# Quarter loads for the last five groups, 128-lane end pieces, and a reordered tail

**Profile.** How to read it: one execution, slowest core, us unless ns; L and a number is a source line. 1 busy time by engine, 2 the same in 40 slices (tenths; PEclk the granted TensorE clock), 3 DMA queues, 4 the chain that set the end, 5 groups by cost and what they waited for, 6 DMA issues and landing times.

```text
span 167.6 us, 2555 instructions
## 1 busy us (share of the span) xinstructions
PE 157.5 (94%) x376; PEld 62.7 (37%) x376; DVE 127.9 (76%) x136; ACT 118.4 (71%) x767; POOL 50.1 (30%) x55
## 2 busy tenths in 40 slices
PE   7699999999799999999999999999999999999860
PEld 7444444434233343333333334433334333333320
DVE  0068788887678888778888778888878888877792
ACT  3066788867857876677777677788677878668662
POOL 3013223422222343222343222234322234322230
PEclk9999999999999999999999999999999999999997
DMA  4999999999999999999999999999999999999700
GB/s 132 290 290 290 290 291 290 290 290 291 292 272 296 289 292 288 291 288 292 288 290 290 292 286 286 288 291 290 290 290 290 288 290 290 292 291 286 139 0 2
DMA packets 89560, 44.81 MB, mean 267 GB/s; under 512 B 2257, under 2 KB 89553, under 8 KB 89553
## 3 DMA queue, kind: packets, MB, share of 16 engines
q1 hardware_dynamic: 89401, 44.71, 110.8%
q10 hardware_dynamic: 152, 0.02, 0.1%
HBM read 44.71 MB, written 0.01 MB: 267 GB/s over the span
## 4 chain that ended last, share of the span: by engine, by line
issue 59%; POOL 22%; PE 11%; DMA 3%; DVE 2%; POOLq 1%; ACTq 1%; DVEq 0%
POOL products L168 22%; PE y L189 10%; DMA w_lanes<-in_L_rec_W_dram 3%; DVE products L241 1%; POOLq L177 1%; DVE end_products L286 1%; ACTq L317 1%; DVE lane_sums L257 0%; DVE lane_sums L245 0%; POOLq L174 0%; PE end_totals L232 0%; DVE weights L263 0%; DVE end_logits L297 0%; DVE logits L292 0%; DVEq L262 0%
## 5 line engine op out<-in xcount | busy, mean ns | idle before, releaser
L189 PE MATMUL y<-x_ring,weights 120*120 120x512 f32 x336 | 150.6, 607 | 3.5 <-DMA x_ring<-in_r_x_dram 2.1
L304 ACT ACTIVATE products<-products 120x128 f32<-120x128 f32 x378 | 111.2, 295 | 42.4 <-DVE products L241 42.4
L241 DVE TENSOR_TENSOR products<-y,x_ring 120x1024 f32<-120x1024 f32 x84 | 102.9, 1225 | 30.3 <-PE y L189 29.1
L189 PEld LDWEIGHTS y<-x_ring,weights 120*120 120x120 f32 x336 | 55.9, 182 | 93.0 <-issue 46.4
L168 POOL TENSOR_TENSOR products<-products 120x448 f32<-120x448 f32 x42 | 47.7, 1136 | 111.9 <-DVE products L241 111.9
L304 ACT ACTIVATION_READ_ACCUMULATOR products<-products (+1 forms) x378 | 70.6, 187 | 0.0
L245 DVE TENSOR_REDUCE lane_sums<-products 120x448 f32 (+1 forms) x42 | 25.6, 609 | 0.1
L212 PE MATMUL y<-zeros 120*120 120x128 f32 x20 | 4.2, 397 | 1.1 <-DVE zeros L260 1.1
L212 PEld LDWEIGHTS y<-zeros 120*120 120x120 f32 x20 | 4.0, 298 | 1.1 <-DVE zeros L260 1.1
L263 DVE TENSOR_TENSOR weights<-w_lanes,mask 120x120 f32<-120x120 f32 x1 | 0.3, 284 | 5.3 <-DMA w_lanes<-in_L_rec_W_dram 5.3
L206 PEld LDWEIGHTS totals<-batch_ones,lane_sums 120*96 120x96 f32 x12 | 2.0, 163 | 3.1 <-issue 3.1
(11 more groups left out here) (14 smaller groups left out, 2.4 us busy)
## 6 DMA issues: line engine op xcount, KB each, us to landing
x_ring<-in_r_x_dram SPq DMA_DIRECT2D x84, 512.0 KB, 7.3
x_end<-in_r_x_dram SPq DMA_DIRECT2D x2, 240.0 KB, 6.5
x_end<-in_r_x_dram SPq DMA_DIRECT2D x1, 120.0 KB, 4.2
w_lanes<-in_L_rec_W_dram ACTq DMA_DIRECT2D x3, 6.2 KB
x_end<-in_r_x_dram SPq DMA_DIRECT2D x1, 40.0 KB, 4.9
out_dram<-logits SPq DMA_DIRECT2D x1, 6.8 KB
out_dram<-end_logits SPq DMA_DIRECT2D x1, 1.2 KB
out_dram<-end_logits ACTq DMA_DIRECT2D x1, 0.0 KB
```

The source lines that it names most:

```text
L189: return nc.tensor.matmul(into, weights[:, :], moving, start=True, stop=True)
L241: nc.vector.tensor_tensor(products[:, g % PRODS, a:b, :], y[:, (g * STEPS + k) % BUFS, :, :], x_ring[0:LANES, g % RING, a:b, :], ALU.mult) ...
L304: last = nc.scalar.activation(prods[:, j, :], prods[:, j, :], ACT.Copy, accum_out=lane_sums[:, bass.ds(first_sum + j * apart, 1)])
```

**Old kernel.**

| What | Value |
|---|---|
| time, median of 3 runs | 169.72 us (169.64 to 170.02) |
| the profiled execution | 169.33 us, its span 167.6 us |
| busy share of the span | PE 94%, DVE 76%, ACT 71%, POOL 30% |
| DMA traffic | 44.81 MB, 267 GB/s over the span, near 290 in most slices |
| mean of one multiply of half a group, L241 | 1225 ns |
| mean of one sum of 7 halved triples on DVE, L245 | 609 ns |
| mean of one halving of 7 triples on POOL, L168 | 1136 ns |
| multiplies of the end pieces, L286 | 676, 682 and 541 ns |
| SPq waiting for DVE (waits) | 52.6 us in total, the longest 1.8 |

**Reference program.**

```python
def _L0_rec_ref(x, W):          # x (2048, 40, 128), W (40, 40)
    F = x.shape[1]
    mask = jnp.triu(jnp.ones((F, F), dtype=x.dtype), k=1)
    gram = jnp.einsum('bfd,bgd->bfg', x, x)
    logit = jnp.einsum('bfg,fg->b', gram, W * mask)
    return logit[:, None]
```

**Patch.** The last five groups are loaded by four DMAs of four triples each instead of two of eight, and TensorE waits before each quarter. The end's eleven triples are dealt out to three pieces with a stride of three (piece i takes triples i, i+3, ...), so that each can be loaded on 128 lanes. VectorE's sum of a group stands between the two multiplies of the next group. The last group's seven triples are halved twice by GpSimd, and the sum of them and one sum of four end triples come after all multiplies. Finished sums become logits in five chunks of eight groups (640 triples), stored together and copied before the last group's multiply; 42 triples and the left-over batches come in the last product.

```diff
-    FIRST = RING
+    FIRST = RING - 1
     ROUNDS = (TRIPLES // G - FIRST) // RING
-    GROUPS = FIRST + ROUNDS * RING
-    END = TRIPLES - GROUPS * G
-    ENDW = END + 1
+    FINAL = FIRST + ROUNDS * RING
+    GROUPS = FINAL + 1
+    QUARTERED = GROUPS - 5
+    END = GROUPS * G
+    APART = 3
+    ENDS = [len(range(i, TRIPLES + 1 - END, APART)) for i in range(APART)]
+    REST_PIECE = (TRIPLES - END) % APART
+    LAST_PIECE = APART - 1
     HEADS = [(a, a + PIECE) for a in range(0, G, PIECE)]
-    ENDS = [(a, min(a + PIECE, ENDW)) for a in range(0, ENDW, PIECE)]
-    END_ON_ACT = [2] * (len(ENDS) - 1) + [1]
-    SHARED = [i for i, (a, b) in enumerate(ENDS) if END_ON_ACT[i] < b - a]
+    END_ON_ACT = [3, 2, 2]
+    END_ON_DVE = APART * 2 + 1
-    BULK = GROUPS * G
-    CHUNK_GROUPS = 6
+    CHUNK_GROUPS = 8
     CHUNK = CHUNK_GROUPS * G
-    EARLY = GROUPS // CHUNK_GROUPS - 1
+    EARLY = GROUPS // CHUNK_GROUPS
     LAST = SUMS - EARLY * CHUNK
...
+    def wide(first, triples):
+        rows = x_rows[first * LANES:(first + 2 * triples) * LANES, :]
+        return rows.rearrange("(g p) d -> p g d", p=2 * LANES)[0:ALL_LANES, :, :]
+    def end_piece(i):
+        triples = ENDS[i] - (i == REST_PIECE)
+        apart = APART * LANES
+        first = (END + i) * LANES - (apart - ALL_LANES)
+        rows = x_rows[first:first + triples * apart, :]
+        return rows.rearrange("(g p) d -> p g d", p=apart)[apart - ALL_LANES:apart, :, :]
+    def first_triple(g):
+        return g // 2 * TURN + g % 2
+    def quarters(g):
+        size = PIECE if g >= QUARTERED else STEP
+        return [(a, a + size, a // PIECE) for a in range(0, G, size)]
+    def times_loaded(g, quarter):
+        return g // RING + 1 if quarter * PIECE % STEP == 0 else 1
...
-        x_end = sb("x_end", [LANES, ENDW, D])
+        x_end = sb("x_end", [ALL_LANES, PIECE, APART, D])
         products = sb("products", [LANES, PRODS, G, D])
-        end_products = sb("end_products", [LANES, ENDW, D])
+        end_products = sb("end_products", [LANES, PIECE, APART, D])
         lane_sums = sb("lane_sums", [LANES, SUMS])
...
-            def load(slot, turn, odd):
-                first_row = (turn * TURN + odd) * LANES
-                rows = x_rows[first_row:first_row + TURN * LANES, :]
-                by_lane = rows.rearrange("(g p) d -> p g d", p=2 * LANES)
-                for k in range(STEPS):
-                    sp.dma_start(x_ring[:, slot, k * STEP:(k + 1) * STEP, :],
-                                 by_lane[0:ALL_LANES, k * STEP:(k + 1) * STEP, :])\
-                      .then_inc(x_loaded[slot][k], 16)
             for g in range(GROUPS):
                 if g >= RING:
                     sp.wait_ge(multiplied, (g - RING + 1) * STEPS)
-                load(g % RING, g // 2, g % 2)
-            for i, (a, b) in enumerate(ENDS):
-                b = min(b, END)
-                sp.dma_start(x_end[:, a:b, :], x_triples[:, GROUPS * G + a:GROUPS * G + b, :])\
-                  .then_inc(end_loaded[i], 16)
+                for a, b, q in quarters(g):
+                    sp.dma_start(x_ring[:, g % RING, a:b, :], wide(first_triple(g) + 2 * a, b - a))\
+                      .then_inc(x_loaded[g % RING][q], 16)
             sp.wait_ge(end_cleared, 1)
-            sp.dma_start(x_end[0:REST * F, END, :], x_rest).then_inc(end_loaded[-1], 16)
+            for i in range(APART):
+                triples = ENDS[i] - (i == REST_PIECE)
+                sp.dma_start(x_end[:, 0:triples, i, :], end_piece(i)).then_inc(end_loaded[i], 16)
+                if i == REST_PIECE:
+                    sp.dma_start(x_end[0:REST * F, triples, i, :], x_rest).then_inc(end_loaded[i], 16)
             sp.wait_ge(logits_ready, 1)
             sp.dma_start(out[0:EARLY * CHUNK * K, :].rearrange("(c p k) o -> p c (k o)", c=EARLY, k=K),
                          logits[:, :, :]).then_inc(stored, 16)
-            sp.wait_ge(logits_ready, 2)
+            sp.wait_ge(end_logits_ready, 1)
...
-            def halve(prods):
-                return nc.gpsimd.tensor_tensor(prods[:, :, 0:D // 2], prods[:, :, 0:D // 2], prods[:, :, D // 2:D],
-                                               ALU.add)
+            def halve(prods, width=D):
+                left, right = prods[:, :, 0:width // 2], prods[:, :, width // 2:width]
+                return nc.gpsimd.tensor_tensor(left, left, right, ALU.add)
             for g in range(FIRST):
                 pool.wait_ge(multiplied, (g + 1) * STEPS)
@@ -177,10 +200,10 @@
                     pool.wait_ge(multiplied, (r * RING + g + 1) * STEPS)
                     halve(products[:, g % PRODS, ON_ACT:G, :]).then_inc(halved, 1)
-            for i in SHARED[:-1]:
-                a, b = ENDS[i][0] + END_ON_ACT[i], ENDS[i][1]
-                pool.wait_ge(end_multiplied, i + 1)
-                halve(end_products[:, a:b, :]).then_inc(end_halved, 1)
+            pool.wait_ge(multiplied, GROUPS * STEPS)
+            halve(products[:, FINAL % PRODS, ON_ACT:G, :]).then_inc(halved, 1)
+            pool.wait_ge(halved, GROUPS)
+            halve(products[:, FINAL % PRODS, ON_ACT:G, :], D // 2).then_inc(quartered, 1)
...
-            def group(g):
-                for a, b in HEADS:
-                    step = g * STEPS + a // STEP
-                    if a % STEP == 0:
-                        pe.wait_ge(x_loaded[g % RING][a // STEP], 16 * (g // RING + 1))
-                    if a % STEP == 0 and step >= BUFS:
-                        pe.wait_ge(multiplied, step - BUFS + 1)
-                    last = columns(y[:, step % BUFS, a % STEP:a % STEP + PIECE, :], x_ring[0:LANES, g % RING, a:b, :])
-                    if b % STEP == 0:
-                        last.then_inc(y_ready, 1)
+            def step(g, k):
+                for a in range(k * STEP, (k + 1) * STEP, PIECE):
+                    q = a // PIECE
+                    if q in [loaded for _, _, loaded in quarters(g)]:
+                        pe.wait_ge(x_loaded[g % RING][q], 16 * times_loaded(g, q))
+                    if a % STEP == 0 and g * STEPS + k >= BUFS:
+                        pe.wait_ge(multiplied, g * STEPS + k - BUFS + 1)
+                    last = columns(y[:, (g * STEPS + k) % BUFS, a % STEP:a % STEP + PIECE, :],
+                                   x_ring[0:LANES, g % RING, a:a + PIECE, :])
+                last.then_inc(y_ready, 1)
             def chunk_totals(c):
                 pe.wait_ge(act_summed, (c + 1) * CHUNK_GROUPS)
@@ -213,49 +236,37 @@
             pe.wait_ge(weights_ready, 1)
             pe.wait_ge(ones_ready, 1)
             for g in range(GROUPS):
-                group(g)
-                done, lag = divmod(g - CHUNK_GROUPS - 2, CHUNK_GROUPS)
-                if lag == 0 and 0 <= done < EARLY:
+                for k in range(STEPS):
+                    step(g, k)
+                done, lag = divmod(g + 1 - CHUNK_GROUPS, CHUNK_GROUPS)
+                if 0 <= done < EARLY and lag == (1 if done == EARLY - 1 else 2):
                     sums = chunk_totals(done)
                     if done == EARLY - 1:
                         sums.then_inc(totals_ready, 1)
-            for i, (a, b) in enumerate(ENDS):
-                pe.wait_ge(end_loaded[i], 16 if b <= END else 32)
+            for i in range(APART):
+                pe.wait_ge(end_loaded[i], 32 if i == REST_PIECE else 16)
                 pe.wait_ge(multiplied, GROUPS * STEPS + i - BUFS + 1)
-                columns(y_end[i], x_end[:, a:b, :]).then_inc(end_y_ready, 1)
+                columns(y_end[i], x_end[0:LANES, 0:ENDS[i], i, :]).then_inc(end_y_ready, 1)
             pe.wait_ge(act_summed, GROUPS)
             pe.wait_ge(dve_summed, GROUPS)
-            pe.wait_ge(end_act_summed, len(ENDS))
-            pe.wait_ge(end_dve_summed, len(SHARED))
+            pe.wait_ge(end_act_summed, APART)
+            pe.wait_ge(end_dve_summed, 1)
             nc.tensor.matmul(end_totals[:, :], lane_sums[:, EARLY * CHUNK:SUMS], batch_ones[:, :],
-                             start=True, stop=True).then_inc(totals_ready, 1)
+                             start=True, stop=True).then_inc(end_totals_ready, 1)
...
-            def multiply(g, ready_before):
-                for k in range(STEPS):
-                    a, b = k * STEP, (k + 1) * STEP
-                    dve.wait_ge(y_ready, ready_before + k + 1)
-                    nc.vector.tensor_tensor(products[:, g % PRODS, a:b, :], y[:, (g * STEPS + k) % BUFS, :, :],
-                                            x_ring[0:LANES, g % RING, a:b, :], ALU.mult).then_inc(multiplied, 1)
+            def multiply(g, k, ready_before):
+                a, b = k * STEP, (k + 1) * STEP
+                dve.wait_ge(y_ready, ready_before + k + 1)
+                nc.vector.tensor_tensor(products[:, g % PRODS, a:b, :], y[:, (g * STEPS + k) % BUFS, :, :],
+                                        x_ring[0:LANES, g % RING, a:b, :], ALU.mult).then_inc(multiplied, 1)
```

(90 more changed lines are left out.)

**After the run.** Run time went down by 1.3%.

The changed kernel takes 167.48 us (median of 6 runs, 167.12 to 168.09) against 169.79 us of the kernel before in the same rounds (median of 6, 169.29 to 170.21): a ratio of 0.9872, 95% interval 0.9849 to 0.9895, or 2.2 us less by the ratio. The profiled executions took 169.33 us before (span 167.6) and 167.12 us after (span 165.4).

A forecast was written before the change was run, and what follows sets the result against it. The prediction took the load stream to bound the kernel until its last landings, then TensorE's products and VectorE's tail. Terms 0.2 + 0.9 + 0.7 + 0.1 - 0.3 = 1.6 us off 169.72 gave 168.1 us, between 167.4 and 169.1.

The forecast's parts named there:

- Quarters: At the last landing: TensorE has half the last step done, leaving about 0.9 us instead of 1.8; 0.9 us off.
- Wide end pieces: Load stream's end: the landing hardly moves, but wider end pieces make the bytes behind it flow faster; 0.2 us off.
- Totals ahead of the last group: TensorE's queue just before the last group: the fifth chunk's totals wait for a sum; about 0.3 us may be added.
- VectorE's tail: VectorE from the last half group's multiply on: 4.2 us with small gaps instead of 4.94; 0.7 us off.
- The store: Last store at the kernel's end: 42 instead of 106 lanes gives at most 0.1 us off.
- The strongest rival: SyncE's load issues: a fixed part per quarter, ten extra issues starve the stream, about 171 us; chance of slower 0.08.

**Why the prediction was right, and where its terms were not.**

The forecast was a faster kernel by 1.6 us, at 168.1, between 167.4 and 169.1; measured were 2.2 to 2.3 us less, 167.48 against 169.79. The direction and the two places (last landings, tail) were right. The time lies only 0.08 us inside the lower end of the range, and the sum came out as near as it did by terms that erred in both directions, which is luck.

**Main cause.** The largest part of the gain is in the loads at the end: the last half group's multiply starts 1.17 us earlier (159.48 to 158.31). With both load changes undone (halves, and end pieces on 120 lanes) and all else kept, it started at 159.85 and the kernel took 168.38 us instead of 167.48: 0.9 us by the medians, 0.8 by the ratios. When loads land is recorded in the trace, and the landings say how the 1.17 us come about (all in us, from one execution each; differences are taken before rounding):

| Kernel | last landing of the last group but one | last landing of the last group (the ring's last) | between them | start of the last half group's multiply | from the ring's last landing to it |
|---|---|---|---|---|---|
| before | 153.12 | 157.43 | 4.31 | 159.48 | 2.06 |
| after | 152.99 | 156.52 | 3.53 | 158.31 | 1.79 |
| halves again | 152.78 | 156.40 | 3.62 | 158.90 | 2.50 |
| end pieces on 120 lanes again | 153.42 | 157.56 | 4.14 | 158.76 | 1.20 |
| both again | 153.49 | 157.79 | 4.30 | 159.85 | 2.06 |
| fifth chunk's totals behind the last group | 152.80 | 156.39 | 3.58 | 157.59 | 1.20 |

The ring's last load landed 0.91 us earlier, and the way from it to the multiply became 0.26 us shorter. Of the 0.91 us, 0.78 are in the loads of the last group, which took 3.53 to 3.62 us in every kernel with end pieces on 128 lanes and 4.14 to 4.31 in every one with 120. The second part of the gain is the shorter way from that multiply to the last copy: 5.47 us before, 4.88 after, 4.65 with both load changes undone. How the two parts share the gain is less sure than that both are there: by the profiles the loads have a little more than half of 2.2 us, by the medians 0.9 of 2.3, and what the kernel without the load changes still gains has a wide interval (ratio 0.992, 0.9881 to 0.996, or 0.7 to 2.0 us).

**Quarters, 0.9 us forecast.** The step was that TensorE has half of the last step done when the last quarter lands, 0.9 us of products less behind the landing. That is well sized where a landing releases TensorE: from the ring's last landing to the multiply it took 2.06 us with halves (before, and with both load changes undone) and 1.20 with quarters, 0.86 less (with 120-lane end pieces, and with the totals moved). It did not get through whole, because in the kernel after no landing held TensorE in the last group: its eight matmul instructions ran in 3.67 us without a pause, and the way was 1.79 us. With halves put back alone, the multiply came 0.59 us later and the time rose from 167.48 to 168.03, within the noise of the two ratios.

**Wide end pieces, 0.2 us forecast.** The step was that the landing of the ring's last load hardly moves, and only the bytes behind it flow faster. This is the step that failed most: that landing moved by 0.91 us, 0.78 of it in the loads of the last group. With 120-lane end pieces alone put back, the stretch from 155 to 157 us ran at 219 instead of 275 GB/s, and the last group's loads took 4.14 us instead of 3.53. The last multiply came 0.45 us later and the time at 167.87, but 0.38 us of that was there when TensorE reached the fifth chunk's totals, from landings that were late before any end piece was issued: quarters and the late start after the totals hid most of the landing's 0.6 us. The first end piece was issued at 152.5 and the ring's last quarter landed at 157.6, so the two were in flight together for 5 us; that they then compete for the same DMA engines is the likely way, though only the delay itself is measured.

**Totals ahead of the last group, 0.3 us against.** This term was under-sized. With the totals moved behind the last group the last multiply started 0.72 us earlier, of which 0.13 was an earlier landing; the way from the ring's last landing was 1.20 us instead of 1.79, so they cost 0.59. Where TensorE is not short of data, what stands in its queue moves the end. The change gave away most of what the quarters won here: 0.91 by the landing, 0.86 by the quarters and 0.59 against make the 1.17 us, where the forecast had 0.2, 0.9 and 0.3 against, or 0.8.

**VectorE's tail, 0.7 us forecast.** The step was less work on VectorE behind the last half group's multiply: from there to the end of its last sum the forecast had 4.2 us, and it took 4.19 (158.31 to 162.50), after 4.94 before. Two small misses cancel in this: the three end multiplies took 1.75 us instead of 1.90, and GpSimd's second halving did not quite fit beside them, since VectorE waited 0.33 us for it. What got through was 0.59 us, since ScalarE now finished later: its 16 sums of the last group and the end pieces (nine of the one, and seven of the other instead of five) follow each other without a gap, and the product of the end totals waited for them. The chain of waits of the kernel after shows it (start us, duration us):

```profile
156.65 1.24 DVE products L263
157.88 0.02 issue
157.90 2.74 ACT products L326 x18
160.64 2.05 ACT end_products L326 x14
162.69 0.24 issue
162.94 0.23 PE end_totals L255 x2
```

The tail hangs on the end of the last half-group multiply but one, 157.88, plus 4.8 us of ScalarE. That is also why the place of VectorE's sum is worth little: with the sum put behind both multiplies again (and the totals late in both kernels) the tail was 5.11 instead of 4.85 us, and the times were not distinguishable (166.89 and 167.14 us). How the rest of the shortening divides between the one merged end sum, the second halving on GpSimd and the earlier copy was not tried.

**The store, 0.1 us forecast.** The stretch behind the last copy fell from 2.65 to 2.21 us between the two profiles, but six profiles of kernels with the same store of 42 lanes showed 2.2 to 2.6 us. The store is not shown to bring anything, and 0.44 of the 2.2 us between the two spans stay without a cause.

**The strongest rival, about 171 us.** It held that ten more load issues on SyncE's queue would starve the stream. The rate from 137 to 155 us was 290 GB/s before and 288 after, with halves instead of quarters 291, and with quarters but 120-lane end pieces 290, so no cost of the quarters is shown. The issues do take longer in all: the first end piece was issued at 152.06 with quarters and at 150.93 with halves. But the ring's last load landed at 156.52 and 156.40, so the stream did not starve. The 0.49 us of an 80-row issue is not a part that every issue adds to the time.

**What to carry to other kernels.**

Before pricing a finer or faster load at the end, ask who ends the wait once it is there: here the data came early enough that TensorE's own queue took over, and a small product standing in it moved the end by 0.6 us. Compare kernels from a landing on, not by the clock of the whole execution: here the same load landed 0.4 us apart in two executions before the change between them could act, while the stretch between two landings of the last loads agreed within 0.2 us among the kernels with the same shape of end pieces. Give the last loads in the queue the same full-width shape as the stream's others, even when some lanes are not used: here it brought the landing of the loads in front of them forward by 0.6 to 0.8 us. When one engine's tail is shortened, find the engine that comes second; here ScalarE, 0.2 us behind, took a part of VectorE's gain.

**What the runs showed of the hardware.**

The same 640 to 680 KB of end pieces left the stream at 275 GB/s on 128 lanes, but at 219 (with quarters) and 199 (before) on 120, with the DMA share at 1.14 to 1.15 each time. Behind such 120-lane pieces the last group of full-width loads, issued before them, took 4.14 to 4.31 us from the landing before it to its own last one, against 3.53 to 3.62 behind 128-lane pieces. The Trainium skill (DMA: Bandwidth & Descriptors, Why a DMA increments its semaphore by 16 and not by 1) says that the number of engines is the largest up to 16 that divides the slowest dimension, 15 for 120 lanes. The direction agrees; an estimate from it, 272 of 290 GB/s, leaves most of the fall unexplained.

By the same section a store of 41 lanes runs on one engine and one of 42 on fourteen. The stretch behind the last copy took 2.3 us with 41 lanes, inside the 2.2 to 2.6 us of the profiles with 42; for 41 pieces of 12 bytes no cost of the single engine can be seen.
